# Experts of a routed layer: most tokens in pieces of 512 with stationary weights

### Which function is being tuned?

```python
logits = x_flat @ Wg
probs = softmax(logits)
top_w, top_idx = top_k(probs, 2)
top_w = top_w / sum(top_w)
h1 = einsum('nc,ech->neh', x_flat, W1)      # 128 -> 512, per expert
h3 = einsum('nc,ech->neh', x_flat, W3)
hidden = silu(h1) * h3
expert_out = einsum('neh,ehc->nec', hidden, W2)   # 512 -> 128
out = einsum('ne,nec->nc', combine, expert_out)
x = layernorm(x + out)
```

### What was edited?

The experts' tokens are now taken in 25 pieces of 512 tokens first (a "quad", four tiles), and what is left in 35 single tiles as before, 135 tiles in all. In a quad, a 128x128 block of the weights is the stationary operand and 512 tokens are moved past it, so that the hidden values come out with the hidden index on the partitions. They go straight into the product with `w2`, with no transpose. A quad has four such steps (u), one for each 128 hidden values. The weights of the quad's expert (1 MB, four 128x512 matrices) are copied from their place in SBUF by DMA to one of two fixed buffers. The scaling by the gate moves from ScalarE to VectorE, and is one operation of 128x512 for a quad. The scatter lags the gather by 12 tiles in place of 10. The table holds the quads and the singles. The buffers of the last normalisation are rearranged, with the sums in place.

```diff
-    SR = 8
-    HR = 4
-    YR = 8
-    LAG = 10
+    SR = 4
+    YR = 12
+    TR = 3
+    LAG = 12
+    AHEAD = 8
...
+        def load_weights(q):
+            e = sp.value_load(table[0:1, 1, q:q + 1], min_val=0, max_val=E - 1)
+            wait(sp, up_done, A * (q - 1))
+            sp.dma_start(w_now[q % 2][:].bitcast(F32), up_all[:, bass.ds(e, 1)].rearrange("p e m f -> p (e m) f").bitcast(F32)
+                         ).then_inc(w_landed[q % 2], 16)
...
         def gather(t):
-            pool.wait_ge(slots_landed[t % SR], t // SR * 16 + 16)
+            n = unit_of(t)
+            if t == tiles_of(n).start:
+                pool.wait_ge(slots_landed[n % SR], n // SR * 16 + 16)
             wait(pool, xT_done, t - XR + 1)
...
         for t in range(TILES + LAG):
             if t >= LAG:
                 scatter(t - LAG)
             if t < TILES:
                 gather(t)
...
+        def quad_high(q):
+            act.wait_ge(xT_done, G * q + G)
+            wait(act, up_done, A * (q - 1))
+            nc.scalar.activation(xg_hi[q % 2][:], XT[:], ACT.Copy).then_inc(xT_hi_done, G)
...
+        for u in range(FIRST):
+            silu(u)
+            if u % A == 1 and u // A + 1 < QUADS:
+                quad_high(u // A + 1)
...
+        def quad_low(q):
+            dve.wait_ge(xT_hi_done, G * q + G)
+            nc.vector.tensor_tensor(xg_lo[q % 2][:], XT[:], xg_hi[q % 2][:].bitcast(F32), ALU.subtract).then_inc(xT_split, G)
...
+        def weigh(n, bank, done):
+            tiles = tiles_of(n)
+            dve.wait_ge(down_done, done)
+            for t in tiles:
+                wait(dve, y_stored[t % YR], t // YR * 16)
+            w = entry[:, tiles.start:tiles.stop, 2:3].bitcast(F32).to_broadcast([P, len(tiles), D])
+            r = tiles.start % YR
+            nc.vector.tensor_tensor(y_sb[:, r:r + len(tiles)], bank[:, 0:len(tiles) * D].rearrange("p (a d) -> p a d", d=D), w,
+                                    ALU.mult).then_inc(y_ready, len(tiles))
...
+        for u in range(FIRST):
+            quad_hidden(u)
+            if u % A == 1:
+                if u // A + 1 < QUADS:
+                    quad_low(u // A + 1)
+                if u >= A:
+                    weigh(u // A - 1, YO[(u // A - 1) % 2], u // A * A)
...
+        def quad_transpose(q):
+            wait(pe, xT_split, G * q)
+            for a in range(G):
+                t = G * q + a
+                pe.wait_ge(x_gathered[t % XR], t // XR * 16 + 16)
+                last = nc.tensor.transpose(XT[:, a * P:a * P + P], xg[t % XR][:], ident[:])
+            last.then_inc(xT_done, G)
+
+        def quad_up(u):
+            q, a = u // A, u % A
+            if a == 0:
+                pe.wait_ge(xT_split, G * q + G)
+                pe.wait_ge(w_landed[q % 2], q // 2 * 16 + 16)
+            wait(pe, hid_ready, u - 1)
+            w, hi, lo = w_now[q % 2], xg_hi[q % 2], xg_lo[q % 2]
+            cols = slice(a * P, a * P + P)
+            for m, h in enumerate((H1[u % 2], H3[u % 2])):
+                nc.tensor.matmul(h[:], w[:, m, cols], hi[:], start=True, stop=False)
+                nc.tensor.matmul(h[:], w[:, m, cols], lo[:], start=False, stop=False)
+                last = nc.tensor.matmul(h[:], w[:, 2 + m, cols], hi[:], start=False, stop=True)
+            last.then_inc(up_done, 1)
+
+        def quad_down(u, e):
...
+            for t in range(G):
+                last = nc.tensor.matmul(YO[q % 2][:, t * D:t * D + D], hidT_sb[u % TR][:, t * P:t * P + P], w[:, a * D:a * D + D],
+                                        start=(a == 0 and t == 0), stop=(a == A - 1), skip_group_check=True)
+            last.then_inc(down_done, 1)
...
+        quad_transpose(0)
+        for u in range(FIRST):
+            quad_up(u)
+            if u % A == 1 and u // A + 1 < QUADS:
+                experts[u // A + 1] = expert(u // A + 1)
+                quad_transpose(u // A + 1)
+            if u >= 2:
+                quad_down(u - 2, experts[(u - 2) // A])
```

More of the change, by code:

```diff
@@ L18 @@
 TOKENS = 8
+QUAD = 512
 def wait_alone(eng, met, *waits):
@@ L115, in attention_phase @@
     table = keep["table"]
-    TILES = table.shape[2]
+    UNITS = table.shape[2]
+    QUADS = 2 * N // QUAD - (E - 1)
+    LIST = [(slice(0, QUADS), QUAD), (slice(QUADS, UNITS), P)]
     region_f = sb("region_f", [P, E])
@@ L121, in attention_phase @@
     tiles = sb("tiles", [P, E])
+    quads_i = sb("quads_i", [P, E], I32)
+    quads = sb("quads", [P, E])
+    capped = sb("capped", [P, E])
+    taken = sb("taken", [P, E + 1])
+    rest = sb("rest", [P, E])
     upto = [sb(f"upto{i}", [P, E]) for i in range(2)]
[L123 to L127, removed]
+    jump = [sb(f"jump{i}", [P, E]) for i in range(2)]
+    tile_i = sb("tile_i", [P, UNITS], I32)
+    tile_n = sb("tile_n", [P, UNITS])
+    past, past_j = (w_raw[:].rearrange("p a b -> p (a b)")[:, n * UNITS * E:(n + 1) * UNITS * E]
                     .rearrange("p (t e) -> p t e", e=E) for n in range(2))
-    expert_f = sb("expert_f", [P, TILES])
-    row_f = sb("row_f", [P, TILES])
+    expert_f = sb("expert_f", [P, UNITS])
+    row_f = sb("row_f", [P, UNITS])
     tri = sb("tri", [P, P], BF16)
@@ L357, in _ @@
         nc.gpsimd.iota(region_i[:], pattern=[[REGION, E]], base=0, channel_multiplier=0).then_inc(route_init, 1)
-        nc.gpsimd.iota(tile_i[:], pattern=[[1, TILES]], base=0, channel_multiplier=0).then_inc(route_init, 1)
+        for units, _size in LIST:
+            nc.gpsimd.iota(tile_i[:, units], pattern=[[1, units.stop - units.start]], base=0, channel_multiplier=0).then_inc(route_init, 1)
         def split_piece(n):
@@ new lines, in make_table, with running @@
+            nc.vector.tensor_copy(tiles[:], tiles_i[:])
+            link(nc.vector.tensor_copy(quads[:], quads_i[:]))
+            def running(src):
+                link(nc.vector.tensor_copy(upto[0][:], src[:]))
+                for k, d in enumerate((1, 2, 4)):
+                    a, b = upto[k % 2], upto[(k + 1) % 2]
+                    nc.vector.tensor_copy(b[:, 0:d], a[:, 0:d])
+                    link(nc.vector.tensor_tensor(b[:, d:E], a[:, d:E], a[:, 0:E - d], ALU.add))
+                return upto[1]
@@ new lines, in make_table @@
+            link(nc.vector.tensor_scalar(capped[:], running(quads)[:], float(QUADS), None, ALU.min))
+            nc.vector.memset(taken[:, E:E + 1], 0.0)
+            nc.vector.tensor_copy(taken[:, 0:1], capped[:, 0:1])
+            link(nc.vector.tensor_tensor(taken[:, 1:E], capped[:, 1:E], capped[:, 0:E - 1], ALU.subtract))
+            link(nc.vector.scalar_tensor_tensor(out=rest[:], in0=taken[:, 0:E], scalar=-float(QUAD // P), in1=tiles[:],
+                                                op0=ALU.mult, op1=ALU.add))
@@ new lines, in make_table @@
+            link(nc.vector.tensor_copy(tile_n[:], tile_i[:]))
+            for k, (units, size) in enumerate(LIST):
+                n_units = units.stop - units.start
+                bound = (capped, total)[k]
+                link(nc.vector.tensor_tensor(past[:, units], tile_n[:, units].unsqueeze(2).to_broadcast([P, n_units, E]),
+                                             bound[:].unsqueeze(1).to_broadcast([P, n_units, E]), ALU.is_ge))
+                link(nc.vector.tensor_tensor(past_j[:, units], past[:, units], jump[k][:].unsqueeze(1).to_broadcast([P, n_units, E]), ALU.mult))
@@ L695, in make_table @@
             nc.vector.tensor_reduce(expert_f[:], past[:], AX.X, ALU.add)
-            link(nc.vector.tensor_tensor(past_j[:], past[:], jump[:].unsqueeze(1).to_broadcast([P, TILES, E]), ALU.mult))
             link(nc.vector.tensor_reduce(row_f[:], past_j[:], AX.X, ALU.add))
-            nc.vector.scalar_tensor_tensor(out=table[:, 0], in0=tile_n[:], scalar=float(P), in1=row_f[:], op0=ALU.mult, op1=ALU.add)
+            for k, (units, size) in enumerate(LIST):
+                link(nc.vector.scalar_tensor_tensor(out=row_f[:, units], in0=tile_n[:, units], scalar=float(size), in1=row_f[:, units],
+                                                    op0=ALU.mult, op1=ALU.add))
@@ L700, in make_table @@
+            singles = LIST[1][0]
+            nc.vector.tensor_copy(table[:, 0, 0:QUADS], row_f[:, 0:QUADS])
+            nc.vector.scalar_tensor_tensor(out=table[:, 0, singles], in0=taken[:, 0:1].to_broadcast([P, UNITS - QUADS]), scalar=float(QUAD),
+                                           in1=row_f[:, singles], op0=ALU.mult, op1=ALU.add)
             nc.vector.tensor_scalar(table[:, 1], expert_f[:], float(E - 1), None, ALU.min)
-        dve.wait_ge(route_init, 6)
+        dve.wait_ge(route_init, 7)
@@ L862, in experts_phase @@
     A = F // P
+    G = QUAD // P
     REGION = N
-    TILES = table.shape[2]
-    SR = 8
-    XR = 16
-    HR = 4
-    YR = 8
-    LAG = 10
+    QUADS = 2 * N // QUAD - (E - 1)
+    FIRST = G * QUADS
+    SINGLES = table.shape[2] - QUADS
+    TILES = FIRST + SINGLES
+    assert A == G and QUADS % 2 == 1
+    XR = 16
+    SR = 4
```

(204 more changed lines are left out.)

56 lines of the change are left out of this document (21 added, 35 removed).

### Where does the old version spend its time?

One profiled execution on the slowest core, in us unless ns is written; L12 is line 12 of the kernel. 1 busy time (PEld: TensorE's weight loads), 2 busy tenths in 40 slices (PEclk: granted clock), 3 DMA queues, 4 the chain that ended last, 5 costly groups with the idle time before them and its releaser, 6 DMA issues. The chain is left out here.

```text
span 1661.6 us, 43453 instructions
## 1 busy us (share of the span) xinstructions
PE 1497.3 (90%) x11448; PEld 1216.6 (73%) x11448; DVE 942.9 (57%) x4033; ACT 1019.0 (61%) x3463; POOL 1030.4 (62%) x1662
## 2 busy tenths in 40 slices
PE   6999999999999999999999999999379999999970
PEld 4777777777777777777777777777258888888860
DVE  4666667566666766766575676657323333333327
ACT  6766666666666666666666666666036666666646
POOL 7856565665656566564756656475456666667644
PEclk9999999999999999999999999999679999999985
DMA  7100000000000000000000000000012232111126
GB/s 219 33 11 11 10 11 10 20 10 10 10 10 11 10 20 10 10 11 10 10 19 11 10 10 11 10 8 11 4 37 49 51 95 102 48 46 49 47 86 243
DMA packets 67620, 58.38 MB, mean 35 GB/s; under 512 B 30736, under 2 KB 56464, under 8 KB 67472
## 3 DMA queue, kind: packets, MB, share of 16 engines
q1 hardware_dynamic: 53136, 33.79, 7.3%
q0 software_dynamic: 13184, 18.85, 4.1%
q10 hardware_dynamic: 1152, 4.19, 0.6%
HBM read 38.49 MB, written 18.30 MB: 34 GB/s over the span
## 5 line engine op out<-in xcount | busy, mean ns | idle before, releaser
L386 POOL TENSOR_TENSOR p_sb<-p_sb,rinv 128x256 f32<-128x256 f32 (+1 forms) x1024 | 493.8, 507 | 396.7 <-DVE rinv L546 395.9
L496 ACT ACTIVATE p_sb<-psS,nmax 128x256 f32<-128x256 f32 (+1 forms) x1024 | 423.7, 424 | 304.9 <-DVE nmax L589 304.9
L589 DVE CUSTOM_DVE_ANT_0 psS<-psS,mask 128x256 f32<-128x256 f32 (+1 forms) x1024 | 336.2, 391 | 133.3 <-PE psS L734 128.1
L553 DVE COPY pT_sb<-psPT 128x384 f32<-128x384 f32 x512 | 283.8, 554 | 8.9 <-PE psPT L745 4.5
L734 PE MATMUL psS<-qk_sb 64*128 64x256 f32 (+1 forms) x2048 | 239.4, 352 | 13.6 <-ACT qk_sb L447 13.6
L734 PEld LDWEIGHTS psS<-qk_sb 64*128 64x128 f32 x2048 | 182.0, 188 | 87.5 <-issue 37.1
L745 PE MATMUL psPT<-ident,p_sb 128*128 128x128 f32 x1536 | 230.3, 285 | 8.1 <-POOL p_sb L386 7.7
L766 PE MATMUL psYZ<-pT_sb,v_sb 128*64 128x256 f32 (+1 forms) x2048 | 223.9, 340 | 0.5 <-ACT yT_sb L468 0.5
L496 ACT ACTIVATION_READ_ACCUMULATOR p_sb<-psS,nmax 128x1 f32 x1024 | 212.7, 208 | 0.0
L745 PEld LDWEIGHTS psPT<-ident,p_sb 128*128 128x128 f32 x1536 | 164.7, 141 | 43.8 <-issue 6.8
L990 POOL DMA_INDIRECT y<-y_sb,slots x136 | 133.8, 984 | 90.0 <-ACT y_sb L1032 87.6
(11 more groups left out here) (141 smaller groups left out, 2690.7 us busy)
## 6 DMA issues: line engine op xcount, KB each, us to landing
xT_raw<-in_xT SPq DMA_DIRECT2D x32, 128.0 KB, 2.1
x_res<-in_x SPq DMA_DIRECT2D x32, 128.0 KB, 2.2
w_raw<-in_w SPq DMA_DIRECT2D x16, 256.0 KB, 6.2
x<-x_cur SPq DMA_DIRECT2D x32, 128.0 KB, 1.9
x_all<-x SPq DMA_DIRECT2D x4, 1024.0 KB, 9.5
ya<-y SPq DMA_DIRECT2D x8, 512.0 KB, 4.5
yb<-y SPq DMA_DIRECT2D x8, 512.0 KB, 5.5
out<-o ACTq DMA_DIRECT2D x8, 512.0 KB, 3.2
```

The costliest lines, as they stand in the source:

```text
L386: last = nc.gpsimd.tensor_tensor(p[:, h, o:o + w], p[:, h, o:o + w], rinv[j][:, h, c:c + 1].to_broadcast([P, w]), ALU.mult)
L496: nc.scalar.activation(p_sb[at.par(0, PB)][:, h * PH + o:h * PH + o + w], S[j][:, h * BANK + o:h * BANK + o + w], ACT.Exp, bias=nmax[j][:, ...
L553: nc.vector.tensor_copy(pT_sb[at.par(off)][:, h * PH:h * PH + PH], PT[:, h * BANK:h * BANK + PH]).then_inc(pT_evac, 1)
L589: nc.vector.tensor_tensor_reduce(out=s_ap, in0=s_ap, in1=mask[:, 2 * P - w:], scale=1.0, scalar=3.0e38, op0=ALU.add, op1=ALU.min, accum_ou ...
```

### How fast was the old version?

| what | value |
|---|---|
| the profiled execution's own time | 1663.4 us |
| its span | 1661.6 us |
| TensorE matmul busy, whole span | 1497.3 us (90%) |
| ScalarE, VectorE, GpSimd busy, whole span | 1019.0, 942.9, 1030.4 us |
| expert phase: first list entries asked for, last down product | 1210.0 us, 1609.3 us |
| TensorE busy between 1300 and 1350 us | 50.00 of 50 us, granted clock 1.00 |
| GpSimd busy between 1300 and 1350 us | 34.30 of 50 us |
| ScalarE copy of 128x512 from PSUM (L1037) | 0.60 us |
| a result scaled by ScalarE, to the start of its scatter | ends at 1301.76 us, scatter starts at 1302.03 us |
| table made by VectorE, last list written by GpSimd | end at 1198.7 us and 1201.6 us |
| 1 MB reads of `x1` in the expert phase (4), to landing | 9.5 us median |

### What was predicted before the run?

It took a closed loop of waits as the bound: 22 rounds of 14.1 us, 310 us, ending the expert phase at 1658 us where 1609 was, 49 us more, plus 5 us for copies: 1719 us, range 1700 to 1745.

### What happened to the run time?

Run time went up by 5.1%.

The kernel after took 1749.21 us, the median of 4 runs (1743.87 to 1759.52), against 1665.19 us of the kernel before, measured beside it. The ratio is 1.0509, with a 95% interval of 1.0465 to 1.0552. It is slower, by some 84 us. The profiled execution has a span of 1748.6 us.

A forecast was written before the change was run, and what follows sets the result against it.

The forecast's parts named there:

- the time before and behind the rounds: Expert phase: third quad's transposes end near 1233 us; after the last quad's, near 1543, steps and singles run to 1658 us.
- closed loop of waits: Expert phase: scaling, scatters and gathers, then the next transposes wait on one another, so each quad pays the whole round, 14.1 us.
- That TensorE bounds the kernel before, and that a quad would take it 9.7 us: Expert phase: a tile takes TensorE 2.85 us without a gap, 0.43 of it transposes; without them a quad takes 9.7 us.
- The round of 14.1 us: Expert phase: GpSimd steps, landing, transpose, high part, low part, scaling and handover sum to 14.1 us, paid 22 times: 310 us.
- seven steps on GpSimd: In each round, seven indirect DMA steps of 1.27 us to the last gather's start, 8.9 us.
- the weights' copies: Copies of the quads' weights may hold gathers up by half a microsecond a round, or 5 us in part.
- The last phase, taken as even: After the expert phase, the last phase was expected to take the same time as before.
- The strongest way to the other side: Round shorter than read, so GpSimd's eight issues of 10.1 us bound: near 1638 us; chance of faster overall 0.11.

### Why the prediction had the mechanism right and the size too small

The kernel took 1749.2 us; the prediction was 1719 us, with a range of 1700 to 1745 and a chance of 0.87 for slower. The direction and the mechanism held; the size was 30 us short. The step that failed is the length of one quad's round, put at 14.1 us and measured at 15.1, with the time before and behind the rounds as a second, smaller part.

**The main cause, shown.** The kernel became slower because a closed loop of waits sets the pace of its 25 pieces of four tiles (quads). A quad's scaled results release, in GpSimd's in-order queue, four scatters and four gathers. With the scatter 12 tiles behind the gather (the lag), the last of those gathers is the very one that the next transposes wait for, and those transposes stand ahead of the next scaling on TensorE (by way of the down product) and on VectorE (by way of the low part). So each of 22 quads pays the whole round, 15.1 us in the mean, although TensorE needs 9.6 us. With a lag of 16 in place of 12, and nothing else changed, the round fell to 10.1 us and the kernel took 1632.3 us, 35 us faster than the kernel before (1667.4 us). With a lag of 13, which takes two of the eight instructions out of the round, it was 12.1 us a round and 1677.5 us. With the lag left at 12 but the down product ahead of the transposes and the scaling ahead of the low part, it was 12.1 us a round and 1677.5 us.

**That TensorE bounds the kernel before, and that a quad would take it 9.7 us:** right. With a lag of 16 the first six rounds, in which TensorE has no gap, took 9.57 us; four single tiles take 11.4 us. The gain of dropping the hidden values' transposes is real, but with the lag of 12 it lies off the path.

**The round of 14.1 us:** the prediction added up seven steps on GpSimd, the landing of the last gather, transpose, high part, low part, scaling and the handover to GpSimd. The list was right, and the sum is the term that was mis-sized: 22 rounds measured 333 us where the prediction put 310. Two parts make up the 23 us:
- The 18 ordinary rounds measured 14.7 us, 0.6 us more than 14.1, which makes 14 us in 22 rounds. The seven steps on GpSimd took 9.0 us, as forecast. From the last gather's start to the high part's it was 3.2 us, where 2.9 was put, and from there to the low part 0.7, where 0.6 was put. The scaling started 0.9 us after the low part in the mean, 1.05 in most rounds, and not 0.7: it waited for a down product that TensorE, just out of its wait for the gather, ran at the lower of its two clocks (1.85 us in one round, with a granted clock of 0.56, against 1.05 us at 1.00).
- Four rounds had a 1 MB read of `x1` in them and measured 17.0 us in the mean, 2.3 us more than the others: 9 us. The prediction had no term for them and gave no reason.

For the weights' copies it allowed half a microsecond a round, 5 us in part. With them left out, 22 rounds took 327.3 us in place of 333.0, and 4 of these 5.7 us were in the four rounds with a read of `x1` (15.9 us for 17.0). That allowance was of the right size, but one execution of each kernel doesn't settle so small a difference.

**The time before and behind the rounds:** the third quad's transposes ended at 1240 us and not at 1233, of which 5 us are the attention phase. Its last work on TensorE ended at 1193.9 us in this execution, at 1189.0 in the kernel before, and at 1187 to 1193 us in four more executions, all with the same code. From the last round to the last down product it took 121 us, and not 115; the runs with lags of 13 and 16 took 119, so this was too small a sum for the change from quads to singles in any case. The last phase, taken as even, cost 2.3 us more. The parts are then 23, 7, 6 and 2 us, less the 5 us that the prediction allowed for the copies: 33 us, which is what lies between the 54 us forecast and the 87 us between the two profiled spans.

**The strongest way to the other side,** that GpSimd's issue of 10.1 us a quad would be the bound and the time near 1638 us: this is just what the kernel with a lag of 16 does, at 1632.3 us. As changed, with a lag of 12, it was not so. That the 1638 comes so near is in part luck: 22 rounds of 10.1 us in place of 14.1 in the prediction's own sum give 1631, and it does not say where the other 7 us are from.

### What carries over to other kernels?

When the unit of work on one engine grows from one tile to four, a lag in an in-order queue that was counted in tiles has to grow with it: what is released in fours is one whole unit later, and a lag of three units here was one too few. Walk the loop on paper before the busy times: follow one released buffer around all the queues back to itself, and add up the round; if it is longer than the busiest engine's share, it sets the pace, and no engine looks full, as here. Order within each queue is a part of the loop, too (with the down product and the scaling moved forward, the round was 12.1 us in place of 15.1): put what releases a waiting engine ahead of what waits for it.

### What did the runs show of the hardware?

GpSimd started indirect DMAs of 128 rows of 512 bytes every 1.24 to 1.30 us, with nothing to wait for, in every run (0.94 to 0.99 us and 0.30 us of pause), at 53 GB/s of traffic as at 196. A gather's rows were there 2.6 us after its start in the median with 1 MB copies of weights beside it, and 2.5 us with these copies left out (2.6 in the kernel before, which has none). With a 1 MB read from DRAM sent 0.6 to 1.0 us before a gather, the transpose that waited for it started 4.6 to 5.1 us after the gather did.

I had not expected the clock to be in the loop. With TensorE idle for some 3.4 us of each 15, the granted clock of the quads' stretch was 0.82 to 0.86 of full speed, against 1.00 in the kernel before and with the lag of 16, with stretches at the lower of the two levels after waits: in the kernel with the down product moved forward, a wait of 2.24 us was followed by 3.6 us at 0.54 and then 7.6 us at 0.99, with TensorE busy throughout. The quad's work still fitted into the round, but the one down product that stood in the loop took up to 1.95 us at the lower clock where it took 1.05 at the higher.
